# Four k-root products issued together, and a new order of instructions and PSUM banks

### What does this kernel compute?

```python
def l2norm(t):
    return t / jnp.clip(jnp.linalg.norm(t, axis=-1, keepdims=True), 1e-12)
...
for l in range(2):                      # _L0_ffn_ref, called before and after the SSM part
    h = shift_token(x); q, k, v = split(h @ wqkv)          # 8 heads of 64
    q = l2norm(q) * qs; k = l2norm(k) * ksc
    q, k = rotary_xpos(q, k)
    x = x + local_attention(q, k, v) @ wo                  # window 64, one window back
    h = layernorm(shift_token(x)) * lg + lb
    a, g = split(h @ w1 + b1)
    x = x + (a * gelu(g)) @ w2 + b2
...
x = x + 0.5 * _L0_ffn_ref(_layernorm(x), ...)
x = x + _L0_attn_ref(_layernorm(x), ...)                   # the SSM part
x = x + 0.5 * _L0_ffn_ref(_layernorm(x), ...)
```

### What does the change do?

`spread_k` issues its four products in one piece, behind one wait, with one increment of `k_spread`; the two users of that semaphore count accordingly. The order of the calls in `step` of all five engines and the bank of every result are new.

```diff
-            def spread_k(g, p):
+            def spread_k(g):
                 if not item(g):
                     return
                 if g == 0:
                     pe.wait_ge(rows_loaded, 16 * PAIRS)
                 pe.wait_ge(k_root_done, g + 1)
-                rows = slice(32 * p, 32 * p + 32)
-                nc.tensor.matmul(bank(B_SPREAD[p]), head_row[rows, :], rk_rows[rows, :], start=True, stop=True).then_inc(k_spread, 1)
+                for p in range(PAIRS):
+                    rows = slice(32 * p, 32 * p + 32)
+                    mm = nc.tensor.matmul(bank(B_SPREAD[p]), head_row[rows, :], rk_rows[rows, :], start=True, stop=True)
+                mm.then_inc(k_spread, 1)
...
-                    act.wait_ge(k_spread, PAIRS * (g - 1) + PAIRS)
+                    act.wait_ge(k_spread, g)
...
-                dve.wait_ge(k_spread, PAIRS * g + p + 1)
+                dve.wait_ge(k_spread, g + 1)
...
-        B_SPREAD = (2, 6, 0, 7)
+        B_SPREAD = (5, 3, 2, 0)
...
-        B_SCORE = ((7, 6), (0, 3), (4, 7), (0, 2))
-        B_T = ((3, 7), (1, 4), (0, 6), (4, 6))
-        B_PV = (7, 3, 2, 6)
+        B_SCORE = ((7, 4), (0, 2), (6, 4), (3, 0))
+        B_T = ((2, 5), (2, 4), (3, 1), (2, 6))
+        B_PV = (6, 6, 7, 6)
...
```

And on ACT, the end of one step and the head of the next:

```diff
+                exps(k - 4, 0, 1)
+                exps(k - 4, 1, 0)
+                exps(k - 4, 1, 1)
+                copy_probs(k - 4, 0, 0)
+                ssm_square(k - 10, "xsq", "xp")
...
+                ln_square(k - 6)
+                copy_probs(k - 5, 0, 1)
+                ssm_log(k - 11, "xln", "xms", B_S_XMS, F_RMS)
+                square(k - 4, 2)
+                ln_log(k - 6)
```

More of the change, by code:

```diff
@@ L80, in bank @@
             return psum[:, i, :]
[L82 to L86, removed]
-        B_SPREAD = (2, 6, 0, 7)
-        B_QSUM = 2
-        B_QTURN = 5
-        B_V = (1, 5, 0, 4)
-        B_SCORE = ((7, 6), (0, 3), (4, 7), (0, 2))
-        B_T = ((3, 7), (1, 4), (0, 6), (4, 6))
-        B_PV = (7, 3, 2, 6)
-        B_WO = 4
-        B_CENT = 1
[L96 to L103, removed]
-        B_S_Y = 2
[L105 to L111, removed]
+        B_IN_TURN = 7
+        B_IN_CENT = 4
+        B_IN_VAR = 2
+        B_P = (1, 5, 2, 5, 1, 3, 5, 2)
+        B_KSUM = 7
+        B_SPREAD = (5, 3, 2, 0)
+        B_QSUM = 4
+        B_QTURN = 4
+        B_V = (0, 1, 5, 3)
+        B_SCORE = ((7, 4), (0, 2), (6, 4), (3, 0))
+        B_T = ((2, 5), (2, 4), (3, 1), (2, 6))
+        B_PV = (6, 6, 7, 6)
+        B_WO = 7
+        B_CENT = 1
+        B_VAR = 4
+        B_G = (6, 0, 1)
+        B_U = (7, 4, 6)
+        B_W2 = 0
+        B_S_CENT = 4
+        B_S_VAR = 3
+        B_S_YMS = 2
+        B_S_BU = 3
+        B_S_Y = 2
+        B_S_XMS = 6
+        B_S_GATE = (2, 6, 4)
+        B_S_VAL = (0, 5, 7)
+        B_S_DOWN = 6
+        B_S_CENT2 = 6
+        B_S_VAR2 = 4
+        B_FIN = 1
         X = sb("X", [D, TOKENS])
@@ L341, in step @@
             def step(k):
+                store(k - 19)
+                if 3 < k < ITEMS + 3 and (k - 3) % UNITS == 0:
+                    load_1((k - 3) // UNITS)
+                if 2 < k < ITEMS + 2 and (k - 2) % UNITS == 0:
+                    load_qk((k - 2) // UNITS)
+                load_values(k - 4)
                 if 2 < k < ITEMS + 2 and (k - 2) % UNITS == 0:
                     load_v((k - 2) // UNITS)
[L344 to L347, removed]
                 load_input(k - 2)
-                load_values(k - 3)
-                store(k - 18)
             for k in range(STEPS):
@@ L587, in step @@
                     pe.wait_ge(shift_ready, 4 * (k - 5) + 3)
+                if of_unit(k - 11):
+                    pe.wait_ge(S["xln"], k - 10)
+                values_out(k - 5, 0)
                 if item(k - 6):
[L589 to L597, removed]
+                    pe.wait_ge(f_ln, k - 5)
                 if item(k - 5):
                     pe.wait_ge(shift_ready, 4 * (k - 5) + 3)
[L600 to L609, removed]
+                if of_unit(k - 2):
+                    pe.wait_ge(in_ready, k - 1)
+                if of_unit(k - 2):
+                    pe.wait_ge(in_sq, k - 1)
+                q_sum(k - 4)
+                if item(k - 5):
+                    pe.wait_ge(shift_ready, 4 * (k - 5) + 4)
+                values_in(k - 4, 0)
                 if item(k - 6):
@@ L614, in step @@
                 if item(k - 4):
+                    pe.wait_ge(swap_done, 8 * (k - 4) + 1)
+                project(k - 4, 4)
+                if item(k - 4):
                     pe.wait_ge(swap_done, 8 * (k - 4) + 3)
-                turn_probs(k - 5, 1, 0)
-                down(k - 6, 2)
+                ssm_gate(k - 11, 0)
+                if item(k - 4):
+                    pe.wait_ge(v_copied, 4 * (k - 4) + 1)
+                ssm_value(k - 11, 0)
+                if item(k - 5):
+                    pe.wait_ge(o_copied, 4 * (k - 5) + 1)
@@ new lines, in step @@
+                ssm_gate(k - 11, 1)
+                if item(k - 4):
+                    pe.wait_ge(q_ln, k - 3)
+                ssm_gate(k - 11, 2)
+                if item(k - 4):
+                    pe.wait_ge(swap_done, 8 * (k - 4) + 4)
+                ssm_value(k - 11, 1)
+                if item(k - 5):
+                    pe.wait_ge(probs_copied, 8 * (k - 5) + 1)
+                if item(k - 4):
+                    pe.wait_ge(swap_done, 8 * (k - 4) + 3)
+                if of_unit(k - 11):
+                    pe.wait_ge(S["silu"], 3 * (k - 11) + 1)
@@ new lines, in step @@
+                turn_probs(k - 5, 1, 0)
+                if of_unit(k - 11):
+                    pe.wait_ge(S["silu"], 3 * (k - 11) + 2)
+                ssm_down(k - 11, 0)
+                if item(k - 6):
+                    pe.wait_ge(x_added, k - 5)
+                ssm_value(k - 11, 2)
+                ssm_down(k - 11, 1)
+                if item(k - 4):
+                    pe.wait_ge(q_ln, k - 3)
+                if of_unit(k - 2):
+                    pe.wait_ge(in_ready, k - 1)
+                if of_unit(k - 2):
+                    pe.wait_ge(in_sq, k - 1)
@@ L618, in step @@
+                in_center(k - 1)
+                if item(k - 6):
+                    pe.wait_ge(f_ln, k - 5)
+                if item(k - 4):
+                    pe.wait_ge(q_ln, k - 3)
+                if of_unit(k - 11):
+                    pe.wait_ge(S["silu"], 3 * (k - 11) + 3)
+                turn_probs(k - 5, 1, 1)
+                ssm_down(k - 11, 2)
                 if item(k - 5):
                     pe.wait_ge(shift_ready, 4 * (k - 5) + 4)
-                if of_unit(k - 4):
-                    pe.wait_ge(in_ln, k - 3)
@@ L622, in step @@
-                in_variance(k - 3)
+                project(k - 4, 5)
+                if item(k - 4):
+                    pe.wait_ge(swap_done, 8 * (k - 4) + 4)
+                if of_unit(k - 11):
+                    pe.wait_ge(S["gated"], 3 * (k - 11) + 2)
+                project(k - 4, 6)
+                if item(k - 5):
+                    pe.wait_ge(o_copied, 4 * (k - 5) + 1)
+                if item(k - 6):
+                    pe.wait_ge(o_copied, 4 * (k - 6) + 4)
+                if of_unit(k - 11):
+                    pe.wait_ge(S["out"], k - 10)
@@ L623, in step @@
+                gate(k - 6, 0)
+                if item(k - 4):
+                    pe.wait_ge(swap_done, 8 * (k - 4) + 3)
+                if of_unit(k - 2):
+                    pe.wait_ge(in_ln, k - 1)
+                in_variance(k - 1)
+                if item(k - 5):
+                    pe.wait_ge(probs_copied, 8 * (k - 5) + 3)
+                if of_unit(k - 1):
+                    pe.wait_ge(in_ln, k)
+                project(k - 4, 7)
                 if item(k - 5):
                     pe.wait_ge(shift_ready, 4 * (k - 5) + 4)
-                ssm_product(k - 11, "var2", "sq2", B_S_VAR2, mean_w, s_sq[:])
@@ L626, in step @@
-                if item(k - 5):
-                    pe.wait_ge(probs_copied, 8 * (k - 5) + 2)
-                values_out(k - 5, 0)
+                if item(k - 4):
+                    pe.wait_ge(v_copied, 4 * (k - 4) + 1)
+                if item(k - 7):
+                    pe.wait_ge(x_done, k - 6)
+                if of_unit(k - 11):
+                    pe.wait_ge(S["gated"], 3 * (k - 11) + 1)
+                gate(k - 6, 1)
+                if item(k - 6):
+                    pe.wait_ge(f_hn, k - 5)
@@ new lines, in step @@
+                if item(k - 6):
+                    pe.wait_ge(f_sq, k - 5)
+                if item(k - 4):
+                    pe.wait_ge(swap_done, 8 * (k - 4) + 5)
+                gate(k - 6, 2)
+                if item(k - 6):
+                    pe.wait_ge(x_added, k - 5)
+                if of_unit(k - 11):
+                    pe.wait_ge(S["gated"], 3 * (k - 11) + 3)
+                up(k - 6, 0)
+                if item(k - 6):
+                    pe.wait_ge(f_ln, k - 5)
```

(187 more changed lines are left out.)

397 lines of the change are left out of this document (88 added, 309 removed).

### Where does the old version spend its time?

The page is one execution under the profiler, slowest core; times in us unless marked ns, Lnnn a source line. Parts: engine busy times, 40 slices in busy tenths (PEclk is TensorE's granted clock), DMA queues, the critical chain, the costliest instruction groups (busy, mean ns, idle before and its releaser), DMA issues.

```text
span 786.7 us, 19468 instructions
## 1 busy us (share of the span) xinstructions
PE 707.9 (90%) x6408; PEld 436.1 (55%) x6408; DVE 532.6 (68%) x1849; ACT 594.2 (76%) x1690; POOL 552.7 (70%) x464
## 2 busy tenths in 40 slices
PE   3678899898999999999999999989898998989864
PEld 1345565556566564564565556646565656666542
DVE  3356676959585857857857768676776769595712
ACT  2249696969788795996986968969696969697852
POOL 2768886898869784676872774859896888778310
PEclk9979999999999999999999999999999999999998
DMA  5311110302020300201001002020100102010200
GB/s 158 93 32 38 21 49 15 86 2 55 1 55 2 82 2 1 73 15 41 9 9 41 15 1 68 15 63 25 32 25 13 43 1 56 2 41 1 69 15 14
DMA packets 16051, 27.15 MB, mean 35 GB/s; under 512 B 2313, under 2 KB 9937, under 8 KB 14929
## 3 DMA queue, kind: packets, MB, share of 16 engines
q1 hardware_dynamic: 15952, 25.90, 13.3%
HBM read 8.08 MB, written 1.05 MB: 12 GB/s over the span
## 4 chain that ended last, share of the span: by engine, by line
PE 61%; DVE 13%; issue 10%; ACT 10%; POOL 3%; DMA 1%; SPq 1%; POOLq 0%; DVEq 0%; ACTq 0%
PE psum L475 7%; PE psum L488 7%; PE psum L449 6%; DVE sc L1248 5%; PE psum L250 5%; PE psum L459 5%; PE psum L252 5%; PE psum L251 5%; PE psum L405 3%; ACT L912 3%; PE psum L534 2%; ACT pr L1006 2%; PE psum L495 2%; PE psum L395 2%; PE psum L413 2%
## 5 line engine op out<-in xcount | busy, mean ns | idle before, releaser
L1006 ACT ACTIVATE pr<-sc,shift 128x128 f32<-128x128 f32 x512 | 198.2, 393 | 1.7
L1533 POOL TENSOR_TENSOR t_sin<-t_swap,rope_l 128x512 f32<-128x512 f32 x128 | 163.6, 1280 | 21.6 <-DVE t_swap L1219 21.6
L1558 POOL TENSOR_TENSOR pr<-pr,r_sum 128x512 f32<-128x512 f32 x128 | 135.7, 1061 | 61.3 <-DVE r_sum L1259 61.3
L1248 DVE CUSTOM_DVE_ANT_0 sc<-psum,mask,neg_rq 128x128 f32<-128x128 f32 x512 | 143.2, 343 | 17.2 <-PE psum L449 17.2
L1211 DVE TENSOR_TENSOR t_cos<-psum,rope_l 128x512 f32<-128x512 f32 x128 | 87.5, 684 | 65.7 <-ACT sq L954 45.7
L1006 ACT ACTIVATION_READ_ACCUMULATOR pr<-sc,shift 128x1 f32 x512 | 98.5, 192 | 0.0
L1219 DVE STREAM_SHUFFLE t_swap<-psum 128x512 f32<-128x512 f32 x128 | 94.5, 738 | 0.0
L954 ACT ACTIVATE sq<-psum 128x512 f32<-128x512 f32 x128 | 74.7, 600 | 19.3 <-PE psum L252 18.9
L449 PE MATMUL psum<-k_sb,q_sb 64*64 64x128 f32 x2048 | 68.8, 276 | 20.5 <-DVE hn L1285 17.1
L1547 POOL TENSOR_TENSOR k_sb<-t_cos,t_sin 128x512 f32<-128x512 f32 x64 | 83.9, 1321 | 2.5
L1550 POOL TENSOR_TENSOR q_sb<-t_cos,t_sin 128x512 f32<-128x512 f32 x64 | 82.3, 1286 | 4.6 <-PE psum L449 4.3
(11 more groups left out here) (128 smaller groups left out, 1505.0 us busy)
## 6 DMA issues: line engine op xcount, KB each, us to landing
v_a<-v_b SPq DMA_DIRECT2D x16, 512.0 KB, 4.5
v_a<-v_b SPq DMA_DIRECT2D x16, 256.0 KB, 5.4
w_qk<-in_w_qk SPq DMA_DIRECT2D x4, 512.0 KB, 6.6
H<-XS SPq DMA_DIRECT2D x16, 128.0 KB, 3.1
H<-XS SPq DMA_DIRECT2D x16, 127.5 KB, 3.6
w<-in_w SPq DMA_DIRECT2D x4, 341.0 KB, 5.6
X<-in_x SPq DMA_DIRECT2D x4, 256.0 KB, 4.8
w_v<-in_w_v SPq DMA_DIRECT2D x4, 256.0 KB, 5.9
```

The costliest lines, as they stand in the source:

```text
L1006: e = nc.scalar.activation(pr[:, m % 2, i, :], sc[:, m % 2, i, :], ACT.Exp, bias=shift[:, m % 2, i:i + 1], scale=-1.0, accum_out=p_sum[:, ...
L1248: op = nc.vector.tensor_tensor_reduce(sc[:, m % 2, i, :], psum[:, B_SCORE[m][h], p * 128:(p + 1) * 128], mask[:, m % 2, :], neg_rq[:, m, p ...
L1533: nc.gpsimd.tensor_tensor(seq_view(t_sin[:, c % 2, :]), seq_view(t_swap[:, c % 2, :]), rope_l[:, layer_of(g), t:t + 1, :].to_broadcast([12 ...
L1558: nc.gpsimd.tensor_tensor(p, p, r_sum[:, m % 2, heads].unsqueeze(2).to_broadcast([128, HALF, 128]), ALU.mult)\
```

### How fast was the old version?

| | us |
|---|---|
| device time, median of 3 runs | 790.09 (789.54 to 791.84) |
| the profiled execution's own time | 788.5 |
| its span | 786.7 |
| TensorE (PE) busy | 707.9, 90% of the span |
| ScalarE (ACT) busy | 594.2, 76% |
| GpSimd (POOL) busy | 552.7, 70% |
| VectorE (DVE) busy | 532.6, 68% |
| from one item's `out_project` to the next, no SSM work (554.15 to 595.68) | 41.5 |
| the same, with SSM work (407.19 to 462.23) | 55.0 |
| PE busy in 300 to 500 / in 500 to 700 | 196.8 / 186.8 of 200 |
| f32 product of 512 columns to the next start, same tile shape (440.61 to 441.47) | 0.86 |
| the same, next product of another shape (561.93 to 562.88) | 0.95 |

### Did it help?

The kernel needs nearly the same time, 0.33% less.

The kernel after takes 785.89 us (median of 20 runs, 783.57 to 790.30) where the kernel before takes 788.84 us (median of 20 runs): a ratio of 0.9967, 95% interval 0.9955 to 0.9979. That is 3 us faster, where 20 were forecast (790 to 770). The profiled execution is the fastest of the 20, 783.57 us, with a span of 781.7 us against 786.7 us before.

What follows compares the result with a forecast made beforehand. TensorE, busy 93 to 98% mid-span, was taken as the bound. Savings of 12.6, 7.6 and 5 us, less perhaps 3, made some 22 us; with waits about unchanged, 790 less 22 gave 768, likeliest 770 us, range 752 to 793.

Steps and rivals of the forecast that it cites:

- Four spread products in one piece take about 1.1 us, and the lone one's time goes: On TensorE, four spreads together take about 1.1 us; the fourth's separate 1.05 us goes in each of 12 steps, 12.6 us.
- the 20 us forecast for it: Merging the spreads on TensorE: 12.6 us from 12 steps without SSM work plus 7.6 us from four with it.
- The forecast of 1.9 us for a step with SSM work: Three spreads take 1.99 us in SSM steps; merging saves about 1.9 us in each of four, 7.6 us.
- Work off TensorE shortens the step by as much: TensorE bounds steps of 41.5 us without SSM work and 55.0 us with it, so less TensorE work shortens them.
- the forecast's terms: Per step on TensorE: 1.05 us (plain) or 1.9 us (SSM) from merging, fewer tile-shape changes, less one more float32/split alternation.
- The work itself, 22 us less on TensorE: TensorE total: 12.6 and 7.6 us from merging, 5 us from fewer tile-shape changes, perhaps 3 us given back.
- The 3 us that it gave back for alternations between float32 and split products: On TensorE, one more alternation between float32 and split products takes back perhaps 3 us of the saving.
- The old waits go and others of about the same size, 2.9 us a step, come: Plain-step TensorE waits, 0.51 us before ln_center and 1.54 us before scores among them, give way to ones at ln_center and ln_var.
- So 790 less 22 gives 768 us: Whole kernel: 22 us less TensorE work comes off 790 us; with a little lost in waits, 770 us is likeliest.
- The way to a slower kernel was ScalarE's eight exponentials ahead of `ln_square`: ScalarE's 4.7 us of exponentials delay ln_var; waits of 4.6 us per step cost 27 us, giving about 795 us; slower 0.19.

### Why was the prediction wrong: the direction was right, the size was not?

The kernel was forecast to go from 790 to 770 us; measured, it went from 788.84 to 785.89 us. The main cause is shown by two runs. TensorE waits for PSUM banks on behalf of products of the SSM, input and result stages also in steps that have no such product. With these waits limited to the steps that have the product, the old order takes 778.3 us and the new one 749.7 us: the change is then worth 28.6 us. With the waits in place the new order pays 36 us for them and the old one 11 us, and 3 us are left.

Below, a full step is one in which all stages of the attention layers have work. Thirteen of them lie between the first product of `project 3` of item 2 and that of item 15; what comes before is called the start, what comes behind the end.

- *Four spread products in one piece take about 1.1 us, and the lone one's time goes.* Right for the products: they take 1.14 us in full steps, with SSM work and without. In the old order with this part alone TensorE was busy 17.4 us less, near the 20 us forecast for it, but the time fell by only 7.5 us. The forecast of 1.9 us for a step with SSM work was not all work: the three spreads that took 1.99 us there held a wait of the third for a logarithm on ScalarE. Put together in the old order, all four wait 1.29 us for it, and such a step went only from 55.0 to 54.9 us. The new table of banks has no such wait. With one of the four set apart again in the new order the kernel took 813.2 us, 27 us more, though that edit also moved another product.
- *Work off TensorE shortens the step by as much.* In the new order a step with SSM work went from 55.0 to 52.0 us, more than the 1.9 us that the forecast's terms give for it, and its four intervals hold 0.7 us of idle time instead of 3.2. It failed in plain steps, which have no SSM work: 41.5 us became 40.4 to 41.4 us, where those terms give 40.3. That the 13 full steps together gained 17.8 us, where the terms give 18.5, is luck, as the misses cancel; some 2.5 us of it, by estimate, is input and result work that only moved to the two ends.
- *The work itself, 22 us less on TensorE.* This was too small: in the 13 full steps, where the terms give 18.5 us, TensorE is busy 566.4 us in the old order and 541.4 us in the new one without the waits for absent products, both at a granted clock of 1.00, and the 2.5 us that moved away do not make up the 25 us. With those waits it is busy 548.5 us, at 0.98: 7.1 us went to a lower clock that the prediction did not price. The 3 us that it gave back for alternations between float32 and split products stand on no row, and no run shows them.
- *The old waits go and others of about the same size, 2.9 us a step, come.* The total was right: 28.8 us of idle time in the 13 full steps before, 28.9 us after. The places were not: neither `ln_center` nor `ln_var`, which were named, waits in a plain step, and one stretch of 2.58 us stands ahead of the transposes of the probabilities. What was waited for was not looked at: the 1.54 us ahead of the scores in the old order ended with VectorE's write of `hn`, which the scores do not read, and the 2.58 us with `t_swap`, which the transposes do not read. That is the sign of a bank. Without the waits for absent products, the idle time of the 13 full steps is 10.9 us in the new order and 18.5 us in the old one.
- *So 790 less 22 gives 768 us.* This is the step that failed. It took the saving of the steps, counted for all 16 items, for that of the whole span, and put the cost of the two ends at nothing. The 13 full steps lost 17.8 us in the profiled executions, but the start gained 5.7 us and the end 7.1 us, 12.8 us together; without the waits for absent products, in both orders, it is 5.6 us. The end has the gate and up products of one more item, 15 in all, since the new order runs them a step later; but most of its loss is again those waits: without them the new one's end is only 1.0 us longer (85.9 and 84.9 us). At the start they are not: without them it is still 4.7 us longer. Nor does its length come from the input stage, of which the new order passes three units ahead of the first projection: with that stage in its old steps the first projection came 6.1 us earlier, the 13 full steps began at 111.2 us as before the edit (111.4), and the kernel took 792.7 us. In the full steps the waits hide still more, 34.2 us without them against 17.8 with them; the sum did not miss this only because it had set the work too low.
- *The way to a slower kernel was ScalarE's eight exponentials ahead of `ln_square`.* It did not come: no wait ahead of `ln_var` stands among TensorE's waits between 100 and 720 us.

What stays open: the profiled executions differ by 5.0 us and the medians by 2.95 us, and no row shows where the other 2 us go in the slower executions. Of the start, 4.7 us are not explained by any run; all that the rows show is that they are idle time of TensorE, which is busy as long as before (75.4 and 75.6 us).

### What carries over to other kernels?

In a software pipeline whose order is fixed once for all steps, look at what each wait protects: a wait for the bank of a product that this step does not have only delays what follows, and these waits were worth 36 us of 786 here. A row that says that a product waited for a tile it does not read is how such a wait shows. And a saving per full step is multiplied by the number of full steps only; the filling and the draining of the pipeline are priced by themselves, with a mark that stands at the same place in both orders.

The Trainium skill ("PSUM — Partial Sum Buffer", PSUM bank collisions raise a hardware error) says that the hardware does not hold back two engines that use the same part of a bank at once, but raises an error; so where the product is there, its wait has to stay. No run here shows a collision.

### What did the runs show of the hardware?

TensorE's granted clock fell behind an idle stretch of 2.58 us in steps that are otherwise about 92% busy: transposes that take 1.07 us took 1.94 us behind it, at a granted clock of 0.50, the lower of its two levels, 1.2 GHz. It did not fall in every such step: behind a stretch of 2.57 us, at 573.38 us, they took 1.07 us. One unbroken stretch is not needed: with one wait taken away it was 0.74 and 1.35 us with 0.63 us of transposes between, and the clock was 0.50 behind them too. In the old order, with about as much idle time per step in more pieces of up to 1.54 us, the 13 full steps ran at 1.00, and so they did in the new order without the waits for absent products. What separates these cases was not tested.

Four products of 32 rows on four groups of rows take 1.14 us, about as long as three (1.13 us). Behind a product of another shape the fourth took 1.05 us from start to start. In the old order and a plain step, taking that away shortened the step by 0.72 us.
